# Batch 0 of a pre-LN linear-attention and ternary FFN block: turned x loaded by DMA in place of TensorE transposes, with new instruction orders

## The edit

x turned of batch 0 comes by two DMAs of 256 KB into `rounded[:, 0]`, a tile not otherwise written until the first FFN weight is rounded (which now waits for xT_lo). The eight transposes (`turn_x0`) go; ScalarE and VectorE read the tile in SBUF. The first part of the constants is loaded behind both halves of xT and x. The products of zeros change in number and place. The lists of all engines are in a new order.

```diff
+        xT0_raw = rounded[:, 0, 0:DH * SEQ].rearrange("p (d n) -> p d n", d=DH)
...
             sp.dma_start(wk_raw[:], wk[:]).then_inc(wk_in, 16)
-            sp.dma_start(cst[:, 0:C_FIRST], const[:, 0:C_FIRST]).then_inc(cst_in, 16)
+            for j in range(2):
+                sp.dma_start(xT0_raw[:, :, part(j)], xT[0][:, :, part(j)]).then_inc(xT0_in[j], 16)
             load_x(0, 0, x0_in[0])
             load_x(0, 1, x0_in[1])
+            sp.dma_start(cst[:, 0:C_FIRST], const[:, 0:C_FIRST]).then_inc(cst_in, 16)
             sp.dma_start(wq_raw[:], wq[:]).then_inc(wq_in, 16)
...
             # GpSimd
+                if n == 0:
+                    pool.wait_ge(s_xT_lo, 2)
...
+            low_of_weight(0)
             pool.wait_ge(cst_in, 16)
             decay_biases(0)
-            low_of_weight(0)
             pool.wait_ge(filled, 1)
             rstd_and_shift(0)
+            low_of_weight(1)
             pool.wait_ge(bqo_in, 16)
             decay_biases(1)
-            low_of_weight(1)
             low_of_k(0, 0)
...
             # ScalarE
-            high_of_weight(0)
             high_of_xT0(0)
             high_of_xT0(1)
+            high_of_weight(0)
             high_of_weight(1)
             high_of_k(0, 0)
             relu_k(0, 0)
-            high_of_y(0, 0)
             high_of_k(1, 0)
             relu_k(1, 0)
+            high_of_y(0, 0)
             sum_abs(0, wu_raw)
             high_of_y(1, 0)
+            sum_abs(1, wg_raw)
             copy_ksum(0)
-            sum_abs(1, wg_raw)
+            copy_kxT(0, 0)
...
             # VectorE
+            low_of_xT0(0)
             centre_weight(0)
+            low_of_xT0(1)
+            norm1_stats_first(1)
             norm1_stats_first(0)
-            norm1_stats_first(1)
             norm1_var(0)
-            low_of_xT0(0)
             centre_weight(1)
-            low_of_xT0(1)
             bias_k(0, 0)
+            bias_k(1, 0)
             norm1_first(0)
-            bias_k(1, 0)
             norm1_first(1)
...
             # TensorE
-            def turn_x0(j):
-
-                pe.wait_ge(x0_in[j], 16)
-                for h in range(DH):
-                    for t in range(2 * j, 2 * j + 2):
-                        last = nc.tensor.transpose(attn_ps[j][:, part(h * 2 + t - 2 * j, P)], x_all[:, t, part(h, P)], ident)
-                last.then_inc(s_xT0, 1)
...
+            pe.wait_ge(warm_zeroed, 1)
+            keep_warm(5)
             pe.wait_ge(mean_filled, 1)
             mean_of_weight(0)
-            pe.wait_ge(warm_zeroed, 1)
-            keep_warm(WARM_PRODUCTS[0])
-            pe.wait_ge(cst_in, 16)
-            turn_x0(0)
-            turn_x0(1)
+            keep_warm(6)
             mean_of_weight(1)
             project_k(0, 0)
             project_k(1, 0)
-            keep_warm(3, down_ps[1])
             project_q(0, 0)
             project_q(1, 0)
             pe.wait_ge(filled, 1)
+            keep_warm(4, down_ps[1])
             sum_k(0)
+            sum_scale(0)
             high_kx(0, 0)
-            sum_scale(0)
-            keep_warm(WARM_PRODUCTS[1])
+            keep_warm(2, down_ps[1])
+            low_kx(0, 0)
             high_kx(1, 0)
-            low_kx(0, 0)
             low_kx(1, 0)
             sum_scale(1)
             keep_warm(2, down_ps[1])
             sum_kv(0)
+            project_k(0, 1)
             turn_qz(0, 0)
             turn_qz(1, 0)
-            project_k(0, 1)
             fold_wo(0)
...
             turn_y2(0)
             project_q(1, 1)
-            keep_warm(2, up_ps[1])
             turn_y2(1)
```

More of the change, by code:

```diff
@@ L38 @@
 HID_SCALE = 0.5
-WARM_PRODUCTS = (8, 6)
 HID_BUFS = 3
@@ L225, in preln_block @@
         cst_in, bqo_in = sem("cst_in"), sem("bqo_in")
+        xT0_in = [sem(f"xT0_in{j}") for j in range(2)]
         x0_in = [sem(f"x0_in{j}") for j in range(2)]
@@ L240, in preln_block @@
         s_y_hi, s_y_lo, s_xb = sem("y_hi_done"), sem("y_lo_done"), sem("xb_done")
-        s_xT0, s_xT_hi, s_xT_lo = sem("xT0_ps"), sem("xT_hi_done"), sem("xT_lo_done")
+        s_xT_hi, s_xT_lo = sem("xT_hi_done"), sem("xT_lo_done")
         s_b_decayed, s_decayed_rstd = sem("b_decayed"), sem("decayed_rstd_done")
@@ L485, in _ @@
             rstd_and_shift(1)
+            round_weight(0, wu_raw)
             x_and_bias(1, 0)
-            round_weight(0, wu_raw)
             round_weight(1, wg_raw)
@@ L490, in _ @@
             rstd2_first(1)
+            low_of_k(0, 1)
             low_of_y(0, 1)
-            low_of_k(0, 1)
             add_halves_of_k(1)
@@ L496, in _ @@
             low_of_y(1, 1)
+            low_of_hidden(0, 0)
             rstd_and_shift(2)
+            low_of_xT(0, 2)
             x_and_bias(0, 1)
-            low_of_hidden(0, 0)
+            low_of_y(0, 2)
             low_of_hidden(1, 0)
             x_and_bias(1, 1)
-            low_of_y(0, 2)
+            low_of_xT(1, 2)
             low_of_hidden(2, 0)
-            low_of_xT(0, 2)
-            low_of_xT(1, 2)
+            rstd2_of(1)
             low_of_hidden(3, 0)
-            rstd2_of(1)
-            low_of_y(1, 2)
             low_of_k(0, 2)
             low_of_hidden(4, 0)
-            low_of_k(1, 2)
             add_halves_of_k(2)
             add_pair_of_k(2)
+            low_of_k(1, 2)
             low_of_hidden(5, 0)
+            low_of_y(1, 2)
+            low_of_hidden(7, 0)
+            rstd_and_shift(3)
+            low_of_xT(0, 3)
             x_and_bias(0, 2)
-            rstd_and_shift(3)
-            low_of_hidden(7, 0)
+            low_of_hidden(0, 1)
             x_and_bias(1, 2)
-            low_of_xT(0, 3)
-            low_of_y(0, 3)
             low_of_xT(1, 3)
+            low_of_hidden(1, 1)
+            low_of_hidden(2, 1)
             x_and_bias(0, 3)
[L523 to L528, removed]
             rstd2_of(2)
-            add_halves_of_k(3)
-            low_of_k(1, 3)
-            add_pair_of_k(3)
             low_of_hidden(3, 1)
             low_of_hidden(4, 1)
+            low_of_k(0, 3)
+            add_halves_of_k(3)
+            add_pair_of_k(3)
+            low_of_y(0, 3)
+            low_of_k(1, 3)
+            low_of_y(1, 3)
             low_of_hidden(5, 1)
@@ L538, in _ @@
             low_of_hidden(1, 2)
+            x_and_bias(1, 3)
             low_of_hidden(2, 2)
@@ L574, in high_of_xT0 @@
             def high_of_xT0(j):
-                act.wait_ge(s_xT0, j + 1)
-                nc.scalar.copy(xT_hi[:, :, part(j)], attn_ps[j][:].rearrange("p (d n) -> p d n", d=DH)).then_inc(s_xT_hi, 1)
+                act.wait_ge(xT0_in[j], 16)
+                nc.scalar.copy(xT_hi[:, :, part(j)], xT0_raw[:, :, part(j)]).then_inc(s_xT_hi, 1)
             def high_of_xT(d, b):
@@ L676, in _ @@
             relu_k(0, 0)
-            high_of_y(0, 0)
             high_of_k(1, 0)
             relu_k(1, 0)
+            high_of_y(0, 0)
             sum_abs(0, wu_raw)
             high_of_y(1, 0)
+            sum_abs(1, wg_raw)
             copy_ksum(0)
-            sum_abs(1, wg_raw)
+            copy_kxT(0, 0)
             high_of_xT(0, 1)
-            copy_kxT(0, 0)
+            high_of_xT(1, 1)
             copy_kxT(1, 0)
-            high_of_xT(1, 1)
+            sum_abs(2, wd_raw)
             high_of_qz(0, 0)
             high_of_qz(1, 0)
-            sum_abs(2, wd_raw)
             high_of_m(0)
+            norm1(0, 1)
             scales_of_up()
-            norm1(0, 1)
-            high_of_y(0, 1)
[L695 to L699, removed]
+            sign_weight(0, quT)
+            high_of_k(0, 1)
+            sign_weight(1, qgT)
+            relu_k(0, 1)
+            high_of_y2T(0)
+            high_of_y(0, 1)
             high_of_k(1, 1)
@@ L703, in _ @@
             norm1(1, 1)
+            high_of_y(1, 1)
             silu_of_up(0, 0)
-            high_of_y(1, 1)
+            silu_of_up(1, 0)
             copy_ksum(1)
             high_of_xT(0, 2)
-            silu_of_up(1, 0)
             copy_kxT(0, 1)
+            high_of_hidden(0, 0)
+            high_of_hidden(1, 0)
+            silu_of_up(2, 0)
             copy_kxT(1, 1)
-            silu_of_up(2, 0)
-            high_of_hidden(0, 0)
             norm1(0, 2)
@@ L715, in _ @@
             silu_of_up(3, 0)
-            high_of_hidden(1, 0)
+            high_of_xT(1, 2)
+            high_of_qz(1, 1)
             high_of_y(0, 2)
-            high_of_xT(1, 2)
-            high_of_hidden(2, 0)
-            high_of_qz(1, 1)
             high_of_m(1)
@@ L723, in _ @@
             sign_weight(2, qdT)
+            high_of_hidden(2, 0)
             silu_of_up(4, 0)
-            high_of_y(1, 2)
[L726 to L733, removed]
+            silu_of_up(5, 0)
+            silu_of_up(6, 0)
+            high_of_hidden(3, 0)
+            high_of_y2(0, 1)
+            high_of_hidden(4, 0)
@@ L734, in _ @@
+            high_of_k(0, 2)
+            relu_k(0, 2)
+            high_of_y2(1, 1)
+            high_of_xT(0, 3)
+            high_of_y(1, 2)
```

(264 more changed lines are left out.)

## The computation

```python
x = x + attn(layernorm(x)); x = x + ffn(layernorm(x))
# attn, 16 heads of 16, n = 512 tokens
Q = relu(y @ Wq.T + bq) * exp(-pos / n);  K = relu(y @ Wk.T + bk) * exp(-pos / n);  V = y @ Wv.T + bv
KV = sum_n K V^T (per head);  Ksum = sum_n K
out = (Q @ KV) / (Q . Ksum + 1e-6);  attn = out @ Wo.T + bo
# ffn, 1024 wide: w_ = ternary(w) = clip(round(w / s), -1, 1) * s, s = mean|w| + 1e-8
ffn = (silu(y2 @ w_up.T) * (y2 @ w_gate.T)) @ w_down.T
```

## Baseline

| | |
|---|---|
| time, median of 3 runs | 164.92 us (164.91 to 165.14) |
| the profiled execution | 165.8 us, its span 164.0 us |
| TensorE (PE) busy | 156.1 us, 95% |
| its weight loads (PEld) | 114.8 us |
| VectorE (DVE) busy | 116.3 us, 71% |
| ScalarE (ACT) busy | 92.0 us, 56% |
| GpSimd (POOL) busy | 96.9 us, 59% |
| chain that ended last | PE 85%, DVE 4%, ACT 4%, DMA 2%, POOL 2% |

### Its profile

One profiled execution on the slowest core, in us unless ns is written; L12 is line 12 of the kernel. 1 busy time (PEld: TensorE's weight loads), 2 busy tenths in 40 slices (PEclk: granted clock), 3 DMA queues, 4 the chain that ended last, 5 costly groups with the idle time before them and its releaser, 6 DMA issues.

```text
span 164.0 us, 2798 instructions
## 1 busy us (share of the span) xinstructions
PE 156.1 (95%) x1014; PEld 114.8 (70%) x1014; DVE 116.3 (71%) x239; ACT 92.0 (56%) x159; POOL 96.9 (59%) x102
## 2 busy tenths in 40 slices
PE   1999999999999999999999999999999999999991
PEld 1489888988875887478876864887677657546670
DVE  0659899897998689749846796899548883355153
ACT  3147688977579935826678026370742562564630
POOL 3776969869966964794199956460252560270700
PEclk9999999999999999999999999999999999999998
DMA  4999970000000000330000030060001106003003
GB/s 158 339 414 424 412 306 2 0 4 0 2 0 2 4 0 0 64 64 4 0 2 0 4 128 0 0 126 6 0 0 79 53 0 128 2 0 132 0 0 128
DMA packets 9373, 12.24 MB, mean 75 GB/s; under 512 B 6672, under 2 KB 6672, under 8 KB 8976
## 3 DMA queue, kind: packets, MB, share of 16 engines
q1 hardware_dynamic: 9360, 12.06, 21.6%
HBM read 8.39 MB, written 2.10 MB: 64 GB/s over the span
## 4 chain that ended last, share of the span: by engine, by line
PE 85%; DVE 4%; ACT 4%; DMA 2%; POOL 2%; issue 1%; DVEq 1%; ACTq 0%
PE down L1418 7%; PE up L1382 7%; PE up L1386 7%; PE gate L1382 7%; PE down L1419 7%; PE gate L1386 7%; PE down L1444 4%; PE gate L1208 2%; PE bank_b L1336 2%; PE bank_a L1348 2%; DMA wk_raw<-in_wk_dram 2%; PE bank_b L1304 1%; PE bank_b L1361 1%; PE bank_b L1365 1%; PE bank_a L1304 1%; PE bank_a L1313 1%
## 5 line engine op out<-in xcount | busy, mean ns | idle before, releaser
L468 POOL TENSOR_TENSOR hid_lo<-hid,hid_hi 128x512 f16<-128x512 f32 x27 | 32.2, 1200 | 40.7 <-ACT hid_hi L655 40.7
L975 DVE SCALAR_TENSOR_TENSOR hid<-silu,hid_scale,gate 128x512 f32<-128x512 f32 x31 | 23.0, 743 | 14.3 <-PE gate L1386 8.4
L647 ACT ACTIVATE silu<-up,up_scale 128x512 f32<-128x512 f32 x32 | 22.0, 686 | 13.5 <-PE up L1386 12.7
L1418 PE MATMUL down<-qdT,hid_hi 128*128 128x256 f16 x120 | 27.7, 273 | 0.0
L1419 PE MATMUL down<-qdT,hid_lo 128*128 128x256 f16 x120 | 27.6, 272 | 0.0
L655 ACT CAST hid_hi<-hid 128x512 f16<-128x512 f32 x31 | 18.9, 617 | 12.4 <-DVE hid L975 7.4
L436 POOL TENSOR_TENSOR k_lo<-kq,k_hi 128x512 fp32r<-128x512 f32 x8 | 10.3, 1293 | 6.5 <-ACT kq L596 6.5
L1418 PEld LDWEIGHTS down<-qdT,hid_hi 128*128 128x128 f16 x120 | 11.7, 98 | 3.3 <-issue 0.5
L1419 PEld LDWEIGHTS down<-qdT,hid_lo 128*128 128x128 f16 x120 | 11.8, 98 | 2.7
L592 ACT ACTIVATE k_hi<-kq 128x512 fp32r<-128x512 f32 x8 | 5.0, 628 | 12.3 <-DVE kq L885 11.2
L827 DVE BATCH_NORM_STATS2 stats<-x_all 128x6 f32<-128x256 f32 x32 | 11.7, 413 | 0.1
(11 more groups left out here) (217 smaller groups left out, 396.6 us busy)
## 6 DMA issues: line engine op xcount, KB each, us to landing
xT_raw<-in_xT_dram SPq DMA_DIRECT2D x3, 512.0 KB, 13.7
x_all<-in_x_dram SPq DMA_DIRECT2D x3, 512.0 KB, 14.4
out_dram<-x_all SPq DMA_DIRECT2D x3, 512.0 KB, 2.7
wu_raw<-in_w_up_dram SPq DMA_DIRECT2D x1, 1024.0 KB, 7.1
wg_raw<-in_w_gate_dram SPq DMA_DIRECT2D x1, 1024.0 KB, 9.9
wd_raw<-in_w_down_dram SPq DMA_DIRECT2D x1, 1024.0 KB, 13.1
x_all<-in_x_dram SPq DMA_DIRECT2D x2, 256.0 KB, 4.3
wvo_raw<-in_wvo_dram SPq DMA_DIRECT2D x1, 512.0 KB, 7.8
```

The costliest lines, as they stand in the source:

```text
L468: nc.gpsimd.tensor_tensor(hid_lo[:, i], hid[:, i], hid_hi[:, i], ALU.subtract).then_inc(s_hid_lo, 1)
L647: nc.scalar.activation(silu[:, e % 2], up_ps[e % 2][:], ACT.Silu, scale=up_scale[:]).then_inc(s_silu, 1)
L975: nc.vector.scalar_tensor_tensor(hid[:, e % HID_BUFS], silu[:, e % 2], hid_scale[:], gate_ps[e % 2][:], ALU.mult, ALU.mult).then_inc(s_hid, 1)
L1418: mm(ps, hid_hi[:, e % HID_BUFS, tok], qdT[:, e], start=e == 0 and (own or t % 2 == 0), stop=False, skip_group_check=True)
```

## Forecast, written ahead of the run

The chain before 35 us was taken as the bound, TensorE being nearly full afterwards. Transposes removed (1.16 us, partly eaten by GpSimd) and fewer warm products (0.88) were to bring 0.7 to 1.1 us to add_attention: 164.0 us, range 163.1 to 165.2.

## Timing with the edit

Run time went up by 1.3%.

The changed kernel took 167.41 us (median of 6 runs, 166.71 to 169.45) against 165.03 us (164.88 to 165.89) before: a ratio of 1.0126, 95% interval 1.0090 to 1.0161. It is slower by about 2.1 us, where 1 us faster had been predicted. The six runs differ by 2.7 us, those of before by 1.0 us. Three of the six show a mean granted clock of 0.977 to 0.990 and took 167.69 to 169.45 us; the others show 1.00 and took 166.71, 166.72 and 167.14 us. The profiled run is the longest of them (169.45 us, clock 0.977), so its first 40 us show more loss than the median has.

What follows compares the result with a forecast made beforehand.

Steps and rivals of the forecast that it cites:

- wq lands about 1.2 us later, and the other weights too, which their slack covers: Weight loads at the start: wq about 1.2 us later, the other weights later too, with slack enough to cover it.
- k is biased 0.5 to 1.1 us earlier: First k of the start: biased at about 11.4 to 12.0 us instead of 12.55, behind work in series on GpSimd.
- The series on GpSimd: GpSimd before the first k: low part of wk (1.27 us), decayed biases (1.85), rstd with decayed rstd (about 1.2).
- low_kx can start about 1 us earlier: TensorE, at 22.23 us before: two warm products for six, 0.88 us less, let it start earlier, y_lo permitting.
- The new orders can win little and lose some tenths: After 35 us: new orders move pieces about in a nearly full TensorE, winning little and losing some tenths.
- the strongest way to slower: Four batches' orders add 1 us TensorE waiting after 35 us; GpSimd's series leaves 0.5 us gain: 165.4 us; slower, chance 0.18.

## Looking back

### Why the prediction was wrong

**The main cause.** The two DMAs that bring x turned go in front of the loads of x and wq of batch 0, and these were not in slack. With the two loads alone added to the kernel before, transposes kept and nothing reading them, the kernel took 166.63 us against 165.08, 1.03% more (0.80 to 1.25), with a clock of 0.997 or more in every run. With the loads in place of the transposes and all orders as before it took 0.60% more (0.29 to 0.91). The eight transposes, 1.16 us on the chain, thus gave back about 0.4%, and their replacement cost 1.0%. The whole change took 1.26% more.

**The step that failed: "wq lands about 1.2 us later, and the other weights too, which their slack covers".** wq was issued at 2.58 us and landed 4.6 us later, at 7.2; after the change it landed at 9.76, 2.6 us later. The term was mis-sized by half: 1.2 us is 0.6 us for each 256 KB, and they cost 1.3. In the kernel before, the means of wq started only at 10.10 us, behind the transposes, so a landing at 9.76 would still have been in time. But with the loads in place of the transposes and the old orders, TensorE was ready for them at 7.97 and waited 1.7 us. In the changed kernel it waited 2.4 us, and the load of wq became the release of the chain. The same step left out x itself: its statistics started at 8.45 us and not at 6.18. In the two kernels with the old orders rstd waits for them (10.45 and 10.63 us, against 8.44). In the changed kernel rstd stands behind the decayed biases and started at 10.99.

**What the wait did to the clock.** The prediction had no term for it. TensorE was idle for 2.4 us ahead of the means of wq and for 1.7 us ahead of the sum of a weight's magnitudes, and in the profiled run the granted clock fell to the lower level (1.2 GHz, a clock of 0.50) behind both. The means of wq took 2.08 us for 0.87. Three of six runs lost clock (0.977 to 0.990) and took 167.7, 168.3 and 169.5 us; the three with a clock of 1.00 took 166.9 on average, 1.0% more than before, which is what the two loads cost alone. So losing the clock goes with 0.8 to 2.6 us more. With 16 more products of zeros in the two waits the clock stayed at 0.995 or more in all six runs, and the time was 166.44 us, 0.64% above before where the change has 1.26%. That is 0.4 us less than the runs with a clock of 1.00 took; why, no profile here shows. The first wait comes with the late load of wq. It takes the new start as well: with the old orders and the same loads it was 1.7 us, the profile shows no lower clock, and one run of ten lost some (0.99). What made the second wait was not tested.

**"k is biased 0.5 to 1.1 us earlier".** The series on GpSimd was seen rightly (low part of wk, decayed biases, rstd) and missed by little: its constants let it go on at 9.19 us where their landing had been put at 7.8, but the low part of wk was done by then, so it ended at 12.30 us in the profiled run and at 12.56 with the 16 products added, not at 11.4 to 12.0. With the products added k was biased at 12.65 us, right behind it. In the profiled run it was biased at 14.08, behind its projection, which the late and slow means of wq held up. In the two profiles whose start is that of the kernel before it was 12.05 and 12.55. No gain was left.

**"low_kx can start about 1 us earlier".** low_kx is the product of k with the low part of y. With the 16 products added it stands in the chain at 22.12 us against 22.23 before: the low parts of y ended at 20.87 (20 had been forecast), and six of the added products, 1.31 us, stood ahead of it. So no run shows what the change from six products of zeros to two is worth by itself.

**A second cost of the late rstd.** With the two loads alone, the low part of wq on GpSimd moved onto VectorE's normalising of y, in front of the second k. Two tiles that took 0.86 us took 1.88, and the second k started at 15.09 us and not at 14.12. The Trainium skill, page "SBUF — State Buffer", section "SBUF: two separate sides", says that VectorE and GpSimd share one pair of ports: a VectorE operation in a two-port mode, or one with two inputs in SBUF beside a GpSimd operation that reads SBUF, and a GpSimd operation keep each other out, and the one that starts first holds the pair for its whole instruction. The trace agrees: VectorE stands for 1.22 us while GpSimd's low part of wq runs for 1.31 us; in which mode VectorE ran there, it doesn't show.

**"The new orders can win little and lose some tenths".** With the start of before and the new orders behind it the kernel took 164.78 us against 165.18, 0.3% less (0.05 to 0.54). Right in size; a loss there, one half of the strongest way to slower that was named, did not come. Its other half, that GpSimd's series eats the gain at the start, did.

**Two theories of the start's orders that fell.** y normalised at its old place, with the 16 products added: 1.0064 times before, as without it. q normalised and turned at its old place, with the 16 products added: 1.0082, no better. What the new orders of the first 35 us cost by themselves stays open. By the times their part is a remainder: 0.64% with the 16 products added, less 0.60% for the loads in place of the transposes with old orders, plus 0.30% that the later orders give, is 0.3%, no larger than the three intervals together. The traces of these two kernels say more: with the same loads and no clock lost, the turning of y2 starts at 36.92 us in the new orders and at 35.45 in the old ones, 1.5 us later, of which 0.4 are products of zeros. But from there the new orders need 127.7 us to the end and the old ones 128.8, so the profiled spans differ by 0.4 us only.

### What to carry to other kernels

Here a transfer at the head of the queue was paid by what stood behind it. Before work is replaced by a load, look up what lands first and what waits for it, and put the load's whole delay on each of those, the statistics as well as the weights; count slack from when their user will be ready after the change, not before it. A load issued and not used prices the delay without the rest of the change. Where TensorE then waits two microseconds near the start, count also the clock it may lose, and compare several runs, not one.

### What the runs showed of the hardware

- Two loads of 256 KB, in pieces of 1 KB (512 packets more under 2 KB), pushed wq back by 2.6 us in the changed kernel (from 7.2 to 9.8) and about as much with the loads alone, where wq's means started at 9.79. Their issue took 0.65 us each; those of x took 0.45 in the kernel before.
- Behind a wait of TensorE of 2.4 us the granted clock fell to 0.50 for some 3 us; half of the six runs show no clock lost.
- The same start doesn't run alike twice. The Trainium skill, page "TensorE: Matmul & The Clock Gate", section "What's actually happening", says that the number of slow matmuls at the start varies from run to run of one kernel. The trace agrees: in two traces of the same start the eight warm products stand in the chain with 3.41 and 3.21 us and the first transposes with 0.72 and 0.44, and the biasing of k behind them starts 0.5 us apart.
- The normalising of q on VectorE took 1.22 us in the kernel before and 2.36 us when it met GpSimd's low part of x turned of batch 1, whose two operations grew from 2.88 to 3.54 us together.
